# Differential attention of a two-layer tower: the third pair of transposed score products issued directly behind the last pair of first scores

**Profiler page.** The page is one execution under the profiler, slowest core; times in us unless marked ns, Lnnn a source line. Parts: engine busy times, 40 slices in busy tenths (PEclk is TensorE's granted clock), DMA queues, the critical chain, the costliest instruction groups (busy, mean ns, idle before and its releaser), DMA issues. The chain is left out here.

```text
span 3513.6 us, 99107 instructions
## 1 busy us (share of the span) xinstructions
PE 3203.7 (91%) x35488; PEld 2520.3 (72%) x35489; DVE 1966.8 (56%) x6035; ACT 1535.1 (44%) x4954; POOL 999.9 (28%) x1444
## 2 busy tenths in 40 slices
PE   3999999999999999506999999769999999979999
PEld 2888888888888888406988888646666666646667
DVE  2666666666666666323444444436777777752332
ACT  1444444444444444202333333236777777742221
POOL 1223333333333332200000000036666666620000
PEclk9999999999999999758999999869999999989997
DMA  5000000000000000111111111110000000000000
GB/s 119 9 12 18 18 18 18 18 18 18 18 18 18 18 19 17 37 54 54 40 41 41 40 42 41 35 68 25 19 18 17 17 17 17 17 7 17 20 19 16
DMA packets 95207, 96.08 MB, mean 27 GB/s; under 512 B 32150, under 2 KB 87544, under 8 KB 94361
## 3 DMA queue, kind: packets, MB, share of 16 engines
q1 hardware_dynamic: 77434, 57.20, 6.0%
q0 software_dynamic: 17408, 33.94, 3.4%
HBM read 56.97 MB, written 33.82 MB: 26 GB/s over the span
## 5 line engine op out<-in xcount | busy, mean ns | idle before, releaser
L1214 ACT ACTIVATE hT<-bank,wb 128x128 f32<-128x128 f32 x816 | 225.8, 376 | 540.3 <-ACTq L1210 540.3
L1443 POOL DMA_INDIRECT yrow<-yslots,yrows x128 | 140.0, 1094 | 830.5 <-POOLq L1328 789.7
L1622 DVE TENSOR_REDUCE nm<-bank 128x3 f32<-128x384 f32 x512 | 260.8, 551 | 137.7 <-PE bank L1761 137.7
L1310 PE MATMUL bank<-moe_w,hT 128*128 x1632 | 301.5, 335 | 0.0
L1310 PEld LDWEIGHTS bank<-moe_w,hT 128*128 128x128 f32 x1632 | 261.5, 190 | 16.6 <-issue 0.2
L458 ACT ACTIVATE probs<-bank,nmax 128x128 f32<-128x128 f32 x768 | 269.5, 399 | 2.7 <-ACTq L455 2.3
L1499 ACT ACTIVATE ex<-bank 128x384 f32<-128x384 f32 x512 | 223.9, 495 | 76.2 <-PE bank L1773 76.2
L106 POOL TENSOR_TENSOR ln_ve<-ln_mv,consts 128x1 f32<-128x1 f32 x192 | 36.4, 190 | 770.5 <-POOLq L105 770.5
L1761 PE MATMUL bank<-ke,qp 32*128 32x384 f32 x1024 | 241.0, 545 | 8.9 <-DVE nm L1622 1.6
L1773 PE MATMUL bank<-qe,kp 32*128 32x384 f32 x1024 | 237.3, 538 | 0.8 <-ACT ex L1499 0.8
L1293 PE MATMUL bank<-zT,wb 128*128 128x128 f32 x1632 | 210.7, 279 | 3.4 <-PEq L1287 0.4
(11 more groups left out here) (322 smaller groups left out, 7465.6 us busy)
## 6 DMA issues: line engine op xcount, KB each, us to landing
zt<-zslots SPq DMA_DIRECT2D x136, 96.0 KB, 1.9
yslots<-yt SPq DMA_DIRECT2D x136, 96.0 KB, 1.6
out<-ob SPq DMA_DIRECT2D x16, 366.0 KB
moe_w<-in_moe_w SPq DMA_DIRECT2D x1, 4608.0 KB, 13.6
moe_w<-in_a SPq DMA_DIRECT2D x1, 2910.0 KB
a<-in_a SPq DMA_DIRECT2D x1, 2880.0 KB
moe_w<-in_moe_w SPq DMA_DIRECT2D x2, 1152.0 KB
zslots<-zrow,slot_ids POOLq DMA_INDIRECT x128, 2.4
```

The lines of the kernel that those rows point to most:

```text
L1214: last = act.activation(hT[p][:, P * m:P * m + P], ps[2 * p + i][:, P * k:P * k + P], ACT.Gelu_apprx_tanh, bias=wb[p][:, F + HF + m:F + HF ...
L1310: last = pe.matmul(ps[4 + p][:, 0:D], hT[p][:, P * m:P * m + P], w2[:, bass.ds(e * (MT * D) + m * D, D)], start=(m == 0), stop=(m == MT - 1))
L1622: v.tensor_reduce(out=nm[x % 2][:, at:at + 3], in_=ps[i][:, 0:N3].rearrange("p (n j) -> p n j", j=P), op=ALU.max, axis=AX, negate=True).th ...
```

**Starting point.**

- time, median of 3 runs: 3514.29 us (3511.49 to 3517.15)
- the profiled execution: 3515.43 us, span in the trace 3513.6 us
- busy share of the span: PE 91%, PEld 72%, DVE 56%, ACT 44%, POOL 28%
- mean TensorE clock granted: 0.953 of full speed

**Computes.**

```python
q = hidden_states @ Wq + bq
k = hidden_states @ Wk + bk
v = hidden_states @ Wv + bv
attn = jnp.einsum('bhqd,bhkd->bhqk', q, k)            # 24 half-heads, scaled
attn = jax.nn.softmax(jnp.nan_to_num(attn), axis=-1)
attn = attn.reshape(bsz, NH, 2, seq_len, seq_len)
attn = attn[:, :, 0] - lambda_full * attn[:, :, 1]
ctx = jnp.einsum('bhqk,bhkd->bhqd', attn, v)
ctx = ctx * rsqrt(mean(ctx * ctx) + EPS) * subln_w * (1.0 - LAMBDA_INIT)
out = ctx.reshape(...) @ Wo + bo
```

**Modification.** In TensorE's order of a step, the two products of `scores_T(b - 4, 2)` move from behind the query projection `q_proj(b - 2)` to in front of it, directly behind the two products of `scores(b - 3, 3)`. No other engine's order changes, and no instruction is added or removed.

```diff
                         k_proj(b - 2)
                     if valid(b - 3):
                         scores(b - 3, 3)
+                    if valid(b - 4):
+                        scores_T(b - 4, 2)
                     if valid(b - 2):
                         q_proj(b - 2)
-                    if valid(b - 4):
-                        scores_T(b - 4, 2)
                     if valid(b - 5):
                         contexts_back(b - 5)
```

**Forecast.** The prediction took TensorE to bound the third stage. 60 steps x 0.82 us = 49 us less gave 3465 us, with 3455 to 3479 us as the range.

**Outcome.**

| | before | after |
|---|---|---|
| time, median | 3514.42 us | 3458.97 us |
| profiled execution, span | 3513.6 us | 3458.2 us |
| mean clock granted | 0.953 | 0.95 |

The account below looks back on a forecast made before the run.

Parts of the forecast that it names:

- TensorE is the bound of the third stage: Third stage: TensorE busy 99.08 us of 100 at full granted clock, VectorE and ScalarE 72 to 73, GpSimd 69.
- 0.82 us less per step: Each third-stage loop step: merging the two lone score pairs saves 2 x 0.84 - 0.86 = 0.82 us.
- the four products share the array on different rows: Merged score pairs: the last first scores use the array's lower half, the third transposed scores the upper; 0.86 us together.
- The price of the pairs: Score pairs in a step: 0.84 us for each alone, 0.86 us for both together, read where two pairs already stood together.
- The moved pair should not wait: Moved transposed pair: its second exponentials end at 2709.09, scores start at 2709.68, 0.59 us of slack, so TensorE should not wait.
- 60 steps gain: Third stage: 63 steps have both pairs, some at start and end are held by other waits; 60 counted, 49 us.

**Why the prediction was right, and where its sum was off.**

The prediction said 3465 us, by shortening each of some 60 steps of the third stage by 0.82 us; the kernel took 3458.97 us, from 3514.42 us (ratio 0.9843, interval 0.9826 to 0.986).

- **The cause.** In each step of the loop, a pair of score products with queries in rows (`scores`, the first scores) and a pair with keys in rows (`scores_T`, the transposed scores), each product on its own 32 rows of TensorE's array, now stand side by side and take 0.86 us together; alone they took 0.84 us each. With them the groups around them shrank, and the step of TensorE, which sets the pace, fell from 12.32 to 11.36 us (0.97 us by the sum of the groups concerned). Two runs show that this neighbourhood, not the earlier issue, is the cause: with one small full-height transpose put between the two pairs the kernel took 3510.81 us, where the kernel before took 3510.11 us beside it; with the transposed pair issued as early as in the change, but alone, it took 3515.22 us against 3513.87 us. The Trainium skill, "TensorEngine Tiling (Array Packing)", section "Tiling Modes", says that different tiles can load weights and multiply in parallel; the starts 0.01 us apart and the 0.86 us agree.
- **TensorE is the bound of the third stage: held.** It was busy 99.08 us of 100 before and 98.96 us after, at the full granted clock. One place of the step depends on VectorE too: where another pair of the same step was made 0.63 us longer, 0.27 us of it came back behind it, at first scores that otherwise start 0.15 us after VectorE has read their banks.
- **0.82 us less per step: the term that was mis-sized.** It measured 0.97 us. The pairs gave the 0.82 us, but only the pairs themselves were priced: the query projection and the context transposes, which the change doesn't touch, fell from 1.09 to 0.99 us and from 0.71 to 0.66 us. A step has two changes fewer between narrow groups (32 rows) and full-height ones, and these two groups were as short with the pairs side by side on the same rows.
- **The reason for it, that the four products share the array on different rows: right for the larger part only.** With the two pairs side by side but on the same rows a step was still 0.34 us shorter than with them apart (3513.91 against 3530.86 us; in both kernels another transposed pair stands on the rows of the first scores beside it too). So about a third of the 0.97 us comes from standing side by side, 0.19 us of it in the pairs and 0.15 us in the groups around them, and 0.63 us from different rows (1.49 against 0.86 us for both pairs). The price of the pairs held all the same, since it was read where two pairs already stood side by side on different rows, and so has both effects in it. The same section of the Trainium skill says that a change of the tiling mode drains the engine. The 0.34 us for two changes fewer agree with that; the traces show the time, not the drain itself.
- **The moved pair should not wait: held.** The exponentials it needs ended 0.60 us before it started, 0.59 us before the change: they follow the same groups at the end of the step before.
- **60 steps gain: nearly held.** 58 steps at full pace won 57.4 us. The first steps won nothing and lost 2.2 us: there gathered rows arrive late (GpSimd waited 3.95 us for a transfer, 3.71 us in the kernel before), TensorE came sooner, waited 2.01 us instead of 0.25 us, and then ran at a granted clock of 0.50, the 1.2 GHz level, over a window where it had 1.00. 57.4 - 2.2 = 55.2 us is the difference at the end of the stage. That the late transfers cause this is read from the waits of the traces; no run changed them.

The 6 us between forecast and measurement are what these misses leave of each other: 58 x (0.99 - 0.82) = 9.9 us more than priced, 2 x 0.82 = 1.6 us for two steps fewer, and the 2.2 us lost at the start. That they partly cancel is luck.

**What to carry to other kernels.**

Where products use only some of the array's rows and TensorE sets the pace, look for two such groups on different rows whose operands are both ready, and put them directly behind one another; here one small full-height operation in between took away everything that this brings. Price such a move by all groups between the two old places, start to start, since the neighbours shorten as well: compare rows of a group behind a narrow and behind a full-height one. Stretches that wait for something else, here the start of the stage, don't gain.

**What the runs showed of the hardware that was not expected.**

Two score pairs on the same 32-row strips, side by side, took 0.75 and 0.74 us, against 0.84 us for a pair between full-height groups, and the full-height groups behind them took 0.05 and 0.10 us less. Four changes between narrow and full-height products became two, and that was worth 0.34 us: 0.19 us in the pairs and 0.15 us in the full-height groups. About 0.17 us for each change is an estimate, half of the 0.34 us.
